# Local attention of two heads at a time in squares of 64 queries, in a fused transformer kernel

### What does this kernel compute?

```python
def _layer(x, wqkv, qs, ksc, wo, lg, lb, w1, b1, w2, b2):
    h = shift_token(x)
    q, k, v = jnp.split(h @ wqkv, 3, axis=-1)        # (b, n, 512) each, then split into 8 heads of 64
    q = l2norm(q) * qs
    k = l2norm(k) * ksc
    q, k = rotary_xpos(q, k)
    o = local_attention(q, k, v)                     # windows of 64: own and the one before
    x = x + o @ wo
    h = layernorm(shift_token(x)) * lg + lb
    a, g = jnp.split(h @ w1 + b1, 2, axis=-1)        # 341 each, padded to 3 x 128 in the kernel
    return x + (a * gelu(g)) @ w2 + b2

def local_attention(q, k, v):
    ...
    sim = jnp.einsum('bhwid,bhwjd->bhwij', bq * 8.0, bk)
    mask = (i < j) | (i > j + WINDOW) | (j == -1)
    sim = jnp.where(mask, -jnp.finfo(sim.dtype).max, sim)
    attn = jax.nn.softmax(sim, axis=-1)
    return jnp.einsum('bhwij,bhwjd->bhwid', attn, bv)
```

### Which lines change?

Queries of two heads are placed block-diagonally for one window of 64 queries: the 128 columns of one matmul are 64 queries of one head and the same 64 queries of the other, against the 128 keys that they may see. A tile then has 8 squares of 128 x 128, handled in two units of 4, instead of 8 heads of 128 x 192. One mask matmul serves a unit. The scale of 8 goes into the rotary table and the inverse norm into q as into k, so scores come out final. The row sum is a DVE reduction, and DVE divides the probabilities before they are transposed. The product with v comes out transposed (v is the stationary side), is copied by ACT into the layout that the output projection wants, and that projection is one plain f32 pass of four matmuls. The v rows of a window and the window before it are joined by SP's DMAs from SBUF to SBUF (v_mix). In the feed-forward the second product is plain f32, comes out by rows of tokens, and its bias enters by a matmul, so no split and no transpose back. Masks are built earlier. Of most functions the added lines alone are shown here, as those of before stand above.

```diff
+            sp.wait_ge(s["x_added"], before[("loc", 0)])
+            for k in range(DEPTH):
+                sp.dma_start(wf[:, k, 0:INNER], d["w3"][k, :, 3 * INNER:4 * INNER]).then_inc(s["ld_wf"], 16)
+                sp.dma_start(wf[:, k, INNER:INNER + CH3 * P], d["w3"][k, :, 4 * INNER + 2 * CH3 * P:L3W])\
+                    .then_inc(s["ld_wf"], 16)
+            sp.wait_ge(s["pool_set"], 6)
+            for layer in range(DEPTH):
+                for t in range(NT):
+                    n = NT * layer + t
+                    sp.wait_ge(s["v3_ready"], n + 1)
+                    if t >= 4:
+                        sp.wait_ge(s["pv3_ps"], 2 * (n - 4) + 2)
+                    sp.dma_start(v_mix[0:WIN, t % 4, :], v_all[0:WIN, t, :]).then_inc(s_vm[t % 4], 16)
+                    if (t + 1) % HT:
+                        if t >= 3:
+                            sp.wait_ge(s["pv3_ps"], 2 * (n - 3) + 2)
+                        sp.dma_start(v_mix[WIN:P, (t + 1) % 4, :], v_all[WIN:P, t, :]).then_inc(s_vm[(t + 1) % 4], 16)
...
+            def out_rows(layer, b, c, n):
+
+                pe.wait_ge(s["prod_ready"], n + 1)
+                if c == 0:
+                    pe.matmul(bank[4 + b], ones3[:, :], b2row[:, layer, :].unsqueeze(1).to_broadcast([1, HT, P]),
+                              start=True, stop=False)
+                for k in range(HT):
+                    last = pe.matmul(bank[4 + b][:, k * P:(k + 1) * P], prod[:, n % 3, k * P:(k + 1) * P],
+                                     wf[:, layer, INNER + c * P:INNER + (c + 1) * P],
+                                     start=False, stop=(c == CH3 - 1 and k == HT - 1))
+                last.then_inc(s["out_ps"], 1)
...
+                def sim(u):
+                    t, pairs = divmod(u, 2)
+                    first = t % HT == 0
+                    if pairs == 0:
                         pe.wait_ge(s["qkT_ready"], 2 * (n0 + t) + 2)
+                    if u >= 2:
+                        pe.wait_ge(s["p3_ready"], u0 + u - 1)
+                    dst = bank[u % 2]
+                    pe.matmul(dst, ident_b[:, :], mask[:, int(first), :].unsqueeze(1).to_broadcast([P, 2, 4 * WIN]),
+                              start=True, stop=False)
+                    for k in range(4):
+                        pair, w = 2 * pairs + k // 2, k % 2
+                        q = qT[:, t % 2, pair, w, :]
+                        if w == 1:
+                            last = pe.matmul(dst[:, k * P:(k + 1) * P], q, kT[:, pair, 2 * t:2 * t + 4:3, :],
+                                             start=False, stop=(k == 3))
+                        elif first:
+                            pe.matmul(dst[:, k * P:k * P + WIN], q, kT[:, pair, 2 * t, :], start=False, stop=False)
+                        else:
+                            pe.matmul(dst[:, k * P:(k + 1) * P], q, kT[:, pair, 2 * t:2 * t + 2, :], start=False, stop=False)
                     last.then_inc(s["sim_ps"], 1)
 
+                def turn_p(u):
+                    pe.wait_ge(s["pn_ready"], u0 + u + 1)
+                    if u >= 2:
+                        pe.wait_ge(s["pT3_odd" if u % 2 else "pT3_even"], (u0 + u) // 2)
+                    for k in range(4):
+                        last = pe.transpose(bank[2 + u % 2][:, k * P:(k + 1) * P], p3[:, u % 2, k, :], ident)
                     last.then_inc(s["pT3_ps"], 1)
 
+                def pv(u):
+                    t, pairs = divmod(u, 2)
+                    pe.wait_ge(s["pT3_odd" if u % 2 else "pT3_even"], (u0 + u) // 2 + 1)
+                    if pairs == 0:
+                        pe.wait_ge(s["v3_ready"], n0 + t + 1)
+                        pe.wait_ge(s_vm[t % 4], mix_count[n0 + t])
+                    if u == 0:
                         pe.wait_ge(s["xlo_ready"], low_at(ja, 1))
+                    else:
+                        pe.wait_ge(s["oT3_ready"], u0 + u)
+                    for k in range(4):
+                        pair, w = 2 * pairs + k // 2, k % 2
+                        v = (v_all[:, t, :] if w else v_mix[:, t % 4, :])[:, pair * P:(pair + 1) * P]
+                        last = pe.matmul(bank[4][:, k * P:(k + 1) * P], v, pT3[:, u % 2, k, :], start=True, stop=True)
                     last.then_inc(s["pv3_ps"], 1)
 
                 def out3(t):
+                    pe.wait_ge(s["oT3_ready"], u0 + 2 * t + 2)
+                    if t == 0:
+                        pe.wait_ge(s["ld_wf"], 64)
                     pe.wait_ge(s["kr_ready"], n0 + min(t + 4, NT))
                     if t > 0:
                         pe.wait_ge(s["x3_added"], n0 + t)
                     for c in range(4):
+                        last = pe.matmul(bank[7][:, 0:P], oT3[:, t % 2, c, :, :].rearrange("p w n -> p (w n)"),
+                                         wf[:, layer, c * P:(c + 1) * P], start=(c == 0), stop=(c == 3))
                     last.then_inc(s["o3_out"], 1)
...
                 sim(0)
+                turn_qk(1, 0)
+                proj(2, 1)
+                for u in range(2 * NT):
+                    t, odd = divmod(u, 2)
+                    if u + 1 < 2 * NT:
+                        sim(u + 1)
+                    if not odd and t + 2 < NT:
+                        proj(t + 2, 2)
+                    if u >= 1:
+                        pv(u - 1)
+                    if odd and t > 0:
+                        out3(t - 1)
+                    if not odd and 0 < t < NT - 1:
+                        turn_qk(t + 1, 0)
+                    turn_p(u)
+                    if not odd:
+                        if t + 3 < NT:
+                            proj(t + 3, 0)
+                        if t + 1 < NT:
+                            turn_qk(t + 1, 1)
+                    elif t + 3 < NT:
+                        proj(t + 3, 1)
+                    if u == 11:
                         shift(0)
+                    if u == 14:
                         turn_x(8 + layer, jf, 0)
+                pv(2 * NT - 1)
...
+                def exps(u):
+                    act.wait_ge(s["nb_ready"], u0 + u + 1)
+                    if u >= 2:
+                        act.wait_ge(s["pT3_ps"], u0 + u - 1)
+                    for k in range(4):
+                        last = act.activation(p3[:, u % 2, k, :], bank[u % 2][:, k * P:(k + 1) * P],
+                                              ACT.Exp, bias=nb3[:, u % 2, k:k + 1])
                     last.then_inc(s["p3_ready"], 1)
 
+                def take_p(u):
+                    act.wait_ge(s["pT3_ps"], u0 + u + 1)
+                    if u >= 2:
+                        act.wait_ge(s["pv3_ps"], u0 + u - 1)
+                    act.activation(pT3[:, 1, :, :].rearrange("p k n -> p (k n)"), bank[3], ACT.Copy).then_inc(s["pT3_odd"], 1)
+
+                def take_o(u):
+                    t, pairs = divmod(u, 2)
+                    act.wait_ge(s["pv3_ps"], u0 + u + 1)
                     if t >= 2:
                         act.wait_ge(s["o3_out"], n0 + t - 1)
+                    o = bank[4].rearrange("p (k n) -> p k n", k=4)
+                    dst = oT3[:, t % 2, 2 * pairs:2 * pairs + 2, :, :].rearrange("p c w n -> p (c w) n")
+                    act.activation(dst[0:LD], o[0:LD, :, 0:WIN], ACT.Copy)
+                    act.activation(dst[LD:P], o[LD:P, :, WIN:P], ACT.Copy).then_inc(s["oT3_ready"], 1)
...
+                    if t > 0:
                         pool.wait_ge(s["kr_ready"], n + 1)
                         if t >= 2:
                             pool.wait_ge(s["qkT_ps"], 2 * n - 2)
-                        step.done(pool.tensor_tensor(qk[:, t % 2, :, :], r1[:, :, :], r2[:, :, :], ALU.add))
-                        step.wait()
-                    k = qk[:, t % 2, 1, :].rearrange("p (h d) -> p h d", h=LH)
-                    pool.tensor_tensor(k, k, rn[:, t % 2, LH:2 * LH].unsqueeze(2).to_broadcast([P, LH, LD]), ALU.mult)\
+                        pool.tensor_tensor(qk[:, t % 2, :, :], r1[:, :, :], r2[:, :, :], ALU.add).then_inc(s["qk_sum"], 1)
+                    pool.wait_ge(s["ssq_ready"], n + 1)
+                    pool.tensor_tensor(rn[:, t % 2, :], ssq[:, t % 2, :], mhalf[:, 0:2 * LH], ALU.pow).then_inc(s["pool_rn"], 1)
+                    if t == 0:
+                        pool.wait_ge(s["first_sum"], layer + 1)
+                    else:
+                        pool.wait_ge(s["qk_sum"], (NT - 1) * layer + t)
+                    pool.wait_ge(s["pool_rn"], n + 1)
+                    both = qk[:, t % 2, :, :].rearrange("p w (h d) -> p (w h) d", h=LH)
+                    pool.tensor_tensor(both, both, rn[:, t % 2, :].unsqueeze(2).to_broadcast([P, 2 * LH, LD]), ALU.mult)\
                         .then_inc(s["qk_ready"], 1)
...
+                def maximum(u):
+                    dve.wait_ge(s["sim_ps"], u0 + u + 1)
+                    dve.tensor_reduce(nb3[:, u % 2, :], bank[u % 2].rearrange("p (k n) -> p k n", k=4), AX.X, ALU.max,
```

(202 more changed lines are left out.)

247 lines of the change are left out of this document (52 added, 195 removed).

### What did one profiled run look like?

How to read it: one execution, slowest core, us unless ns; L and a number is a source line. 1 busy time by engine, 2 the same in 40 slices (tenths; PEclk the granted TensorE clock), 3 DMA queues, 4 the chain that set the end, 5 groups by cost and what they waited for, 6 DMA issues and landing times.

```text
span 924.3 us, 12871 instructions
## 1 busy us (share of the span) xinstructions
PE 705.6 (76%) x4605; PEld 600.1 (65%) x4605; DVE 510.8 (55%) x1326; ACT 374.5 (41%) x841; POOL 342.7 (37%) x323
## 2 busy tenths in 40 slices
PE   5795498648997763575998289789988677998876
PEld 4584488535964663454997169568877555787864
DVE  6875211357646232462333776786676368766646
ACT  2551356216522220222222166365554246655533
POOL 5102765271006573037453703355253006352301
PEclk9997699968978997587999689799899879998998
DMA  5120696500003573006976102000000000000000
GB/s 206 46 64 6 214 337 220 176 27 1 1 1 125 167 216 103 1 11 220 305 244 204 40 0 72 0 1 1 1 1 1 1 1 0 2 1 1 2 0 23
DMA packets 47049, 70.38 MB, mean 76 GB/s; under 512 B 4380, under 2 KB 34666, under 8 KB 46730
## 3 DMA queue, kind: packets, MB, share of 16 engines
q0 software_dynamic: 13344, 44.05, 14.2%
q1 hardware_dynamic: 33642, 25.50, 8.7%
HBM read 57.61 MB, written 11.93 MB: 75 GB/s over the span
## 4 chain that ended last, share of the span: by engine, by line
PE 26%; DVE 13%; issue 8%; POOL 6%; ACT 4%; DMA 4%; SPq 0%; DVEq 0%; POOLq 0%
PE ps L913 4%; PE ps L484 3%; PE ps L749 3%; PE ps L943 2%; PE ps L485 2%; PE ps L486 2%; DVE nb L2056 2%; POOL yg L1425 2%; PE ps L567 2%; PE ps L926 1%; DMA xsl<-xs_rows 1%; POOL rn L1457 1%; DMA y_rows<-ysb 1%; PE ps L766 1%; PE ps L912 1%
## 5 line engine op out<-in xcount | busy, mean ns | idle before, releaser
L1352 POOL TENSOR_TENSOR rstd<-ve,mhalf 128x4 f32<-128x4 f32 x20 | 20.5, 1026 | 267.2 <-DVE ve L1517 267.2
L1400 POOL DMA_INDIRECT wring<-in_w,widx x96 | 91.3, 951 | 58.9 <-PE ps L766 39.8
L1281 ACT ACTIVATE p<-ps,nb,rq 128x192 f32<-128x192 f32 (+1 forms) x128 | 62.6, 495 | 82.6 <-DVE nb L2056 77.4
L1457 POOL TENSOR_TENSOR rn<-ssq,mhalf 128x16 f32<-128x16 f32 x16 | 46.5, 2908 | 128.7 <-DVE ssq L2040 128.7
L766 PE MATMUL ps<-wring,prod 128*128 128x128 f32 (+1 forms) x484 | 69.8, 284 | 3.7 <-DVE prod L1908 1.9
L1908 DVE TENSOR_TENSOR prod<-gate,ps 128x384 f32<-128x384 f32 (+2 forms) x48 | 23.7, 494 | 80.3 <-ACT gate L1195 80.1
L766 PEld LDWEIGHTS ps<-wring,prod 128*128 128x128 f32 (+1 forms) x484 | 62.2, 198 | 5.9 <-DVE prod L1908 3.8
L567 PE MATMUL ps<-v_bd,pT 128*128 128x144 f32 x480 | 63.9, 289 | 1.6 <-ACT pT L1078 1.6
L567 PEld LDWEIGHTS ps<-v_bd,pT 128*128 128x128 f32 x480 | 61.2, 193 | 2.3 <-ACT pT L1078 2.3
L2054 DVE TENSOR_REDUCE mx<-ps 128x2 f32<-128x384 f32 (+1 forms) x64 | 33.5, 523 | 52.9 <-PE ps L913 52.4
L913 PE MATMUL ps<-kT,qT 128*128 128x192 f32 (+1 forms) x256 | 62.7, 351 | 0.0
(11 more groups left out here) (296 smaller groups left out, 1836.2 us busy)
## 6 DMA issues: line engine op xcount, KB each, us to landing
xsl<-xs_rows SPq DMA_DIRECT2D x20, 256.0 KB, 5.3
y_rows<-ysb SPq DMA_DIRECT2D x20, 256.0 KB, 3.5
xs_rows<-xsl SPq DMA_DIRECT2D x8, 256.0 KB, 3.5
w_raw<-in_w SPq DMA_DIRECT2D x2, 832.0 KB, 6.3
wring<-in_w,widx POOLq DMA_INDIRECT x96, 5.4
w_raw<-in_w SPq DMA_DIRECT2D x2, 768.0 KB, 4.7
ctx_rep<-in_ctx_rep SPq DMA_DIRECT2D x1, 1280.0 KB, 8.1
aw<-in_aw SPq DMA_DIRECT2D x1, 1024.0 KB, 10.0
```

The lines of the kernel that those rows point to most:

```text
L1281: last = act.activation(p3[:, q % 2, hh, 2 * P - w:2 * P], bank[q % 2][:, hh * 192:hh * 192 + w], ACT.Exp, bias=nb3[:, t % 2, h:h + 1], sc ...
L1400: pool.indirect_dma_start(w_slot(m, n)[:, 0:WIDTH[m]], None, w, bass.IndirectOffsetOnAxis(widx[:, b, j:j + 1], 0)).then_inc(s_w[n % RING[m ...
L1457: last = pool.tensor_tensor(rn[:, t % 2, :], ssq[:, t % 2, :], mhalf[:, 0:2 * LH], ALU.pow)
```

### How fast was the old version?

| | us |
|---|---|
| median of 3 runs | 919.27 (917.24 to 922.13) |
| profiled execution, its own time | 926.13 |
| profiled execution, span | 924.3 |
| PE busy | 705.6 (76%) |
| DVE busy | 510.8 (55%) |
| ACT busy | 374.5 (41%) |
| POOL busy | 342.7 (37%) |

### What happened to the run time?

New time over old: 0.9593, so faster.

The kernel takes 884.22 us (median of 4 runs, 881.40 to 884.76) against 920.7 us before (917.24 to 926.01): a ratio of 0.9593, 95% interval 0.954 to 0.9645. It is 36.5 us faster, inside the predicted range, at about two thirds of the saving that was forecast.

A forecast was written before the change was run, and what follows sets the result against it. The prediction took PE to set the pace before, with DVE close behind, and DVE with waits across engines after. It summed 919 - 48 (tiles) - 8 (ends) + 3 (starts) = 866 us, range 843 to 888.

The forecast's parts named there:

- The limit after: Tile of the last two layers: DVE, with waits across engines, sets about 12 us, 1.5 us of it added for POOL.
- Its own work: DVE's work in a tile: 11.9 us, less about 5.3 us, plus about 2.9 us, leaving about 9.5 us.
- PE's sum: PE's busy time in a tile of the last two layers: from 13.0 us to about 9.5 us.
- Its price for four transposes: PE in a tile: four transposes take 0.77 us, so losing 8 of probabilities and 4 of output saves 2.3 us.
- The v products: PE in a tile: the v products keep their columns, eight of 64 columns taking 0.84 us, so no saving.
- Scores: PE in a tile: scores shrink from 8 x 192 to 8 x 128 columns, saving about 0.9 us.
- the output projection: PE in a tile: twelve passes become four dearer ones, saving about 0.4 us.
- the 48 us forecast: Tiles of the last two layers: 3 us less each, 48 us saved over 16 tiles.
- the ends of the layers: Ends of the last two layers: losing the split, the copy and the transposes back saves about 8 us.
- The starts: Starts of the last two layers: about 3 us longer, as q now waits for POOL too.
- the way that the prediction gave for a loss: Serial steps push a tile to 15.5 us while POOL delays the starts: 925 us; chance of slower 0.03.
- the forecast of 53 us: Whole kernel's saving, from 919 to 866 us: tiles 48 and ends 8 saved, starts 3 added.

### Why was the prediction right in direction and too large in size?

**The main cause.** The kernel got faster because a tile of 128 tokens lost work on both engines that made up its length, PE above all: it fell from 15.04 to 11.47 us. Of these 3.6 us, 1.4 us were PE's waits on DVE. With one part of the change alone in the kernel before (POOL scales q, so that four small bias products and two scalings go from DVE) the tile took 13.67 us, PE was busy for 13.63 us of it, and the kernel only fell to 0.9845 of its time. The other 2.2 us came off because PE's own work fell from 13.67 us to about 9.3 us; the rest of that fall doesn't show, as other limits took over at 11.5 us. That PE's work was the larger limit shows again with a third of the keys left out of the kernel before: the tile fell by 2.97 us for 3.13 us less on PE, and the kernel to 0.9656 of its time. With 1.4 us of idle PE work added instead, the tile grew by 0.45 us only, as that work filled the waits first.

**The limit after was named in part.** The prediction said that DVE, with waits across engines, would set about 12 us a tile, with 1.5 us of it behind POOL. In the kernel after, DVE has hardly a gap, 11.18 us of 11.47, and 2.5 us of that are spent behind POOL (two divisions of 1.55 and 2.32 us that take 0.69 us undisturbed). Its own work is about 8.9 us where 9.5 was forecast, so two errors nearly cancel in that sum. But DVE isn't the only limit. With the divisions read from PSUM they all took 0.69 us and DVE worked for 8.93 us of a tile, yet the tile was still 11.04 us: a chain from PE's v products over ACT's copies of the output, of q and of k back to PE's scores stood close behind. With 1.4 us more on PE in the kernel after, the tile was 11.86 us, with DVE at work for 8.97 us. So the 2.5 us behind POOL cost a tile about 0.5 us. The kernel with the divisions read from PSUM took 874.65 us, 9.6 us less, but its last stage was only 2.5 us shorter in the traces; the rest isn't shown to come from the divisions.

The Trainium skill, "SBUF — State Buffer", section "Who interferes with whom", says that a DVE instruction with two SBUF inputs contends with a GpSimd instruction that reads SBUF. Its section "Summary: rules for kernel authors" says of the two that the second one to issue fully blocks until the first finishes. The trace agrees for POOL's sum and product, with each held-up division of the tile shown ending about 0.54 us after POOL's operation. It doesn't for POOL's inverse norm, which reads SBUF too: with 1.4 us more on PE in the kernel after, seven divisions ran wholly under one and took 0.69 us each.

**PE's sum was near, by errors that cancelled.** The prediction took 3.6 us off PE's busy 13.0 and came to 9.5 us; about 4.3 us came off 13.63. Its price for four transposes, 0.77 us, came from a stretch at a granted clock of 0.66; at 1.00 four take 0.44 us, so the twelve that went were 1.3 us and not 2.3. The v products were thought to keep their cost, but fell from 3.4 to 1.8 us a tile: eight instructions of 64 columns took 0.84 us before, eight of 128 columns take 0.89 us now, and there are half as many. Scores gave 1.4 us where 0.9 was forecast, the output projection 0.4 as forecast. Of these 4.7 us about 0.4 us went again, because transposes of q and k and projections that now have waits between them show longer.

**The tiles gave more than the 48 us forecast** in the two traces, 54.9 us, but the clock has a part in that. In the kernel with the feed-forward part alone, tiles 1 to 7 of the two layers run the same code as before; they took 215.9 us there at a granted clock of 0.97, and 223.4 us in the trace of before at 0.92 and 0.95. Against the former the tiles gave 47.3 us. Two tiles of the first layer before took 17.2 and 16.2 us at granted clocks of 0.80 and 0.89; with the 1.4 us of idle PE work added they were 14.5 and 15.3 us, at 1.00.

**The step that failed: the ends of the layers, forecast at 8 us saved, gave nothing** (+0.2 us in the traces). The prediction counted what the feed-forward loses (split, copy, transposes back) and not what it gains on PE: a bias matmul of 512 f32 columns ahead of each half's first product, 1.05 us at a granted clock of 1.00 and 2.0 us at 0.50. With the feed-forward part alone in the kernel before, the time was 930.96 us, ratio 1.0065 (1.001 to 1.0121), and the ends of its layers took 2.3 and 4.0 us longer than before. In the traces of before and after, the way from the last v product to the third of the feed-forward's six units became 1.1 and 2.7 us shorter, and the way from there to the layer's end 1.6 and 2.4 us longer, with bias matmuls of 2.3 and 3.1 us in it. No run leaves these out alone, so their share is read from the traces and not shown by a run.

**The starts were mis-sized:** 3 us forecast, 6.8 us measured. PE in order of time, after:

```profile
608.70 0.44 PE L933 MATMUL ps<-kT,qT 128*128 128x128 f32 x2
613.65 0.66 PE L916 MATMUL ps<-cst,qk 128*128 128x128 f32 x4 [4.51 <-POOL qk L1471]
614.07 0.65 PE L507 MATMUL ps<-w_hi,x_hi 128*128 128x512 f32 x1
```

PE has issued the first tile's scores and stands for 4.5 us until POOL has summed, taken the norms and scaled q and k of the second tile. The same wait was 1.66 us before, when POOL scaled k alone (1.04 us; both take 1.91 us) and PE had a later place for it in its order. This is one half of the way that the prediction gave for a loss, POOL delaying the starts; the other half, a tile of 15.5 us, did not come.

**The balance.** Against the forecast of 53 us, the ends miss 8.2 and the starts 3.8, the tiles give 6.9 more: 47.9 us in the last stage of these two traces. The stages ahead, which the change hardly touches (about 1 us for the bias rows' matmuls), took 6.3 us longer in the profiled execution after, and the profiled execution before was 5.4 us slower than its median, that of after 0.3 us: 47.9 - 6.3 - 5.4 + 0.3 = 36.5 us.

### What carries over to other kernels?

Find the own work of the engine that seems to set the pace, by relieving its rival or by adding idle work to it: "busy 14.08 of 15.04 us" hid 1.37 us of waits, and the added work went into them first. When the first engine is relieved, price the second one with its waits, and look at where the operands of its new operations lie: a DVE division with two SBUF operands beside a busy POOL took 1.5 to 2.3 us instead of 0.69, and reading one operand from PSUM removed that. But a second engine that is busy nearly all the time isn't yet what sets the pace: taking 2.5 us of hold-ups from DVE gave 0.5 us a tile, because a chain across PE and ACT of 11.04 us stood behind its 11.47. A bias that moves from an elementwise operation into a matmul of one row still costs PE its 512 columns, 1.05 us at a granted clock of 1.00, where the four products of 128 columns behind it took 0.8 to 0.9 us.

### What did the runs show of the hardware that was not expected?

- A matmul instruction of 64 f32 columns cost nearly as much as one of 128: 0.105 us each (eight in 0.84 us) against 0.11 us (eight in 0.89 us), both at a granted clock of 1.00 and with a weight load of 128 columns in front. The Trainium skill, "TensorE: Matmul & The Clock Gate", section "Back-to-back issue gap", says that the spacing in a stream of weight loads and matmuls is set by both. The trace fits that: half the columns behind the same weight load saved 0.005 us.
- The contention also cost POOL: in the kernel after, its inverse norm took 3.35 us where a division of DVE was under way at its start, and 2.9 us otherwise. Its product took 2.38 us instead of 1.91 where a division had started 0.08 us ahead of it; that division took 0.69 us.
- The code ahead of the last stage, nearly the same in eight profiles (the mask copies, some loads of weights and 1 us of matmuls differ), brought the stage's first product at anything from 577.3 to 592.0 us. A difference of a few us between single traces, or between medians of a few runs, is to be read stage by stage.
